# Query, key and value projections in fp32 in place of three fp16 products, with all lists of work ordered anew

### What is the reference?

```python
# first layer
h = relu(einsum('ts,bsh->bth', adj, x @ Wg0 + bg0))
h = relu(einsum('ts,bsh->bth', adj, h @ Wg1 + bg1))
for p in 1..4:                      # an LSTM over windows of p positions
    wins = h[:, :nw * p].reshape(B * nw, p, H)
    h[:, last position of each window] = lstm_last(Wih[p-1], Whh[p-1], bih[p-1], bhh[p-1], wins)
x = layernorm(x + h)
# second layer: attention with four heads of 32, masked by adj == 0
q, k, v = split(x @ W)
attn = softmax(q k^T / sqrt(32) + where(adj == 0, -inf, 0))
x = layernorm(x + attn v)
```

### What does the change do?

The turned x is copied out of PSUM by ScalarE as one fp32 tile, `x1_t`; the fp16 parts of it, and those of the projection weight, are gone, with VectorE's subtraction for every quad and the two set-up steps for the weight. A projection of a query or key quad is one fp32 matmul of 128 x 512 in place of three fp16 ones; a value quad is four fp32 matmuls of 128 x 128 in place of twelve fp16 ones. They wait for ScalarE's copy, and the bank of the turn is free after it. The weight has a tile of its own. The lists of all five engines are in a new order, with new banks. Of the lists only the first line of TensorE's is shown.

```diff
     "PE": """
...
-        0g00/0 0g10/1 0g01/2 0g11/3 0g02/4 0g12/5 0g03/6 0g13/7 0cA0/0 0g20/1 0g30/2 0cA2/3 0g21/4 0cA3/5 0g31/6
...
+        0g00/0 0g10/1 0g01/2 0g11/3 0g02/4 0g12/5 0g03/6 0g13/7 0cA0/0 0g20/1 0cA2/2 0g30/3 0g21/4 0cA3/5 0g31/6
...
-EMPTIED = {"s": "max_done", "e": "expo_done", "t": "mix_evac", "q": "mix_evac",
+EMPTIED = {"s": "max_done", "e": "expo_done", "t": "hi_done", "q": "mix_evac",
            "k": "mix_evac", "v": "mix_evac", "h": "mix_evac", "m": "mix_evac"}
...
-        wqkv_hi = sb("wqkv_hi", [P, 3 * D], F16)
-        wqkv_lo = sb("wqkv_lo", [P, 3 * D], F16)
...
-        x1t_hi = sb("x1t_hi", [P, 2, W], F16)
-        x1t_lo = sb("x1t_lo", [P, 2, W], F16)
+        x1_t = sb("x1_t", [P, 2, W], F32)
...
-        wqkv_sb = prob_t[:, 0, 0:3, :]
+        wqkv_sb = sb("wqkv_sb", [P, 3 * D], F32)
...
-            sp.dma_start(wqkv_sb, wqkv.rearrange("d (n e) -> d n e", n=3)).then_inc(wqkv_in, 16)
+            sp.dma_start(wqkv_sb[:], wqkv).then_inc(wqkv_in, 16)
...
                     if g == 0:
-                        pe.wait_ge(S["wqkv_lo_done"], 1)
-                    pe.wait_ge(S["mix_evac"], after("mix_evac", g, "t", q))
+                        pe.wait_ge(wqkv_in, 16)
+                    pe.wait_ge(S["hi_done"], after("hi_done", g, "t", q))
                     bank_free(g, letter, q)
                     c = slice(0, D) if kind == "query" else slice(D, 2 * D)
-                    three(bank(g, letter, q), wqkv_hi[:, c], wqkv_lo[:, c], x1t_hi[:, q % 2, :],
-                          x1t_lo[:, q % 2, :]).then_inc(S["mix_mm"], 1)
+                    pe.matmul(bank(g, letter, q), wqkv_sb[:, c], x1_t[:, q % 2, :], start=True,
+                              stop=True).then_inc(S["mix_mm"], 1)
...
                 for b in range(QB):
                     t = slice(b * T, (b + 1) * T)
-                    mm = three(bank(g, "v", q)[:, t], x1t_hi[:, q % 2, t], x1t_lo[:, q % 2, t],
-                               wqkv_hi[:, c], wqkv_lo[:, c])
+                    mm = pe.matmul(bank(g, "v", q)[:, t], x1_t[:, q % 2, t], wqkv_sb[:, c], start=True, stop=True)
...
-            def wqkv_high(g):
-                act.wait_ge(wqkv_in, 16)
-                act.activation(wqkv_hi[:].rearrange("p (n e) -> p n e", n=3), wqkv_sb, ACT.Copy).then_inc(S["wqkv_hi_done"], 1)
...
             def high(kind, letter):
                 def go(g, q):
-                    dst = x1t_hi[:, q % 2, :] if kind == "turn" else part[kind, "hi"][:, q, :]
+                    dst = x1_t[:, q % 2, :] if kind == "turn" else part[kind, "hi"][:, q, :]
                     act.wait_ge(S["mix_mm"], after("mix_mm", g, letter, q))
                     act.activation(dst, bank(g, letter, q), ACT.Copy).then_inc(S["hi_done"], 1)
...
-            def wqkv_low(g):
-                dve.wait_ge(S["wqkv_hi_done"], 1)
-                dve.tensor_tensor(wqkv_lo[:].rearrange("p (n e) -> p n e", n=3), wqkv_sb,
-                                  wqkv_hi[:].rearrange("p (n e) -> p n e", n=3), ALU.subtract).then_inc(S["wqkv_lo_done"], 1)
...
             def low(kind, letter):
                 def go(g, q):
-                    hi, lo = ((x1t_hi[:, q % 2, :], x1t_lo[:, q % 2, :]) if kind == "turn"
-                              else (part[kind, "hi"][:, q, :], part[kind, "lo"][:, q, :]))
+                    hi, lo = part[kind, "hi"][:, q, :], part[kind, "lo"][:, q, :]
                     dve.wait_ge(S["hi_done"], after("hi_done", g, letter, q))
                     dve.tensor_tensor(lo, bank(g, letter, q), hi, ALU.subtract).then_inc(S["mix_evac"], 1)
...
-                        "t": low("turn", "t"), "q": low("query", "q"), "k": low("key", "k"), "v": value_low,
+                        "q": low("query", "q"), "k": low("key", "k"), "v": value_low,
```

More of the change, by code:

```diff
@@ L78 @@
[L78 to L82, removed]
@@ new lines @@
+        0g22/7 0g32/1 0g23/2 0cB0/3 0g33/4 0cB2/6 0cB3/0 0cC0/7 1g00/1 0cC2/5 1g10/2 0cC3/4 1g01/6 0cE0/3 1g11/1
+        1g02/5 0cE2/0 0cE3/2 0cD0/7 1g03/6 0cD2/1 1g12/4 0cD3/5 1cA0/0 1g20/3 1cA2/1 1g13/6 1g21/2 1cA3/4 0cG0/7
+        1g30/3 0cG2/1 1g22/5 1g31/2 0cG1/6 1g23/0 0cG3/3 1cB0/4 1g32/1 1cB2/5 2g00/2 1cB3/6 1cC0/7 1g33/0 1cC2/1
+        2g01/5 1cC3/3 0cI0/2 2g10/4 0cI2/1 2g02/0 0cI3/5 1cE0/6 2g11/4 1cE2/1 2g03/2 1cE3/7 1cD0/0 1cD2/3 1cD3/1
+        2g20/5 0cK0/6 0cK2/2 2g12/3 0cK1/4 2g21/5 0cK3/0 1cG0/2 2g22/7 1cG2/4 2g23/5 1cG1/3 2g13/6 1cG3/1 0cM0/7
@@ new lines @@
+        3g00/0 0cM2/4 2g30/5 0cM1/3 3g01/2 0cM3/6 1cF0/0 3g02/4 1cF2/1 2g31/5 1cF3/3 0cO0/2 2g32/7 0cO2/4 0cO3/6
+        1cI0/1 2g33/0 1cI2/5 1cI3/7 0cF0/4 0cF2/2 0cF3/3 0cQ0/5 0cQ2/6 0cQ1/1 0cQ3/2 1cH0/4 1cH2/6 1cH1/1 1cH3/3
+        0cH0/5 0cH2/6 0cH1/1 3g10/7 0cH3/2 0cS0/4 0cS2/0 0cS1/6 3g11/1 0cS3/3 1cK0/5 3g12/7 1cK2/0 1cK1/6 1cK3/1
+        0cJ0/2 0cJ2/4 0cJ3/7 0cU0/0 0cU2/3 0cU1/6 0cU3/5 1cJ0/4 1cJ2/2 1cJ3/3 1cM0/1 1cM2/6 1cM1/7 1cM3/0 0cL0/2
+        0o0/4 0cL2/5 0o1/6 0cL1/4 0cL3/7 2cA0/5 2cA2/3 2cA3/1 1cL0/4 3g03/3 1cL2/2 1cL1/0 1cL3/6 0cN0/5 0t0/2
@@ new lines @@
+        0cN2/7 3g20/3 0cN1/0 0k0/2 0cN3/4 2cB0/7 0q0/3 2cB2/6 0t1/0 2cB3/2 1cO0/5 3g13/1 1cO2/6 0v0/3 1cO3/4
+        0cP0/7 0q1/0 0cP2/6 0k1/5 0cP3/2 2cE0/6 0s00/7 2cE2/5 2cE3/7 1cN0/4 0s01/2 1cN2/5 0s02/6 1cN1/0 0s03/2
+        1cN3/5 0cR0/6 0cR2/2 3g21/0 0cR1/4 0h0/2 0cR3/3 1cQ0/0 0s10/7 1cQ2/4 0s11/6 1cQ1/2 0s12/7 1cQ3/4 2cG0/5
+        0e00/2 2cG2/3 0s13/0 2cG1/6 0e01/7 2cG3/2 0cT0/4 0h1/3 0cT2/1 0v1/0 0cT1/7 3g22/6 0cT3/5 1cP0/3 3g30/1
+        1cP2/0 0e02/2 1cP3/6 1cS0/7 3g31/4 1cS2/1 0m00/0 1cS1/3 0e10/2 1cS3/5 0cV0/1 0e03/4 0e11/0 0cV2/6 3g32/2
@@ new lines @@
+        0cV1/3 0cV3/7 1cR0/4 1cR2/0 1cR1/2 0m01/5 1cR3/6 2cI0/3 0e12/1 2cI2/0 0o2/5 0o3/7 2cI3/2 2cC0/1 0m10/0
+        2cC2/4 0e13/5 2cC3/7 1cU0/4 3g23/3 1cU2/5 1cU1/6 1cU3/1 2cD0/5 2cD2/2 2cD3/7 2cK0/6 4g00/3 3g33/4 2cK2/2
+        0t2/0 2cK1/3 1o0/5 2cK3/1 0k2/2 0t3/4 1o1/0 2cF0/5 0m11/3 0q2/7 2cF2/6 0v2/0 2cF3/2 3cA0/6 0k3/7 3cA2/4
+        0q3/5 3cA3/3 2cM0/1 1t0/4 2cM2/7 0s20/2 2cM1/6 0s21/7 2cM3/4 2cH0/2 0s22/5 2cH2/6 0s23/7 2cH1/3 1q0/5
+        2cH3/1 3cB0/0 1k0/6 3cB2/7 0h2/3 3cB3/5 1cT0/2 0s30/4 1cT2/3 0s31/7 1cT1/6 0s32/1 1cT3/0 2cJ0/4 0s33/3
@@ new lines @@
+        2cJ2/7 0e20/6 2cJ3/5 3cE0/7 0e21/2 3cE2/6 1s00/4 3cE3/1 2cO0/3 2cO2/4 2cO3/6 1cV0/0 1cV2/7 1cV1/5 0h3/4
+        1cV3/3 2cL0/7 0v3/4 2cL2/5 1t1/0 1o2/3 1o3/5 2cL1/6 0e22/2 2cL3/3 3cC0/5 1s01/2 3cC2/6 1q1/1 3cC3/0
+        2cQ0/7 1k1/2 2cQ2/6 0m20/4 2cQ1/3 0e30/5 2cQ3/6 3cD0/1 1s02/5 3cD2/2 1s03/3 3cD3/4 2cN0/7 0e23/2 2cN2/5
+        4g01/0 2cN1/1 0e31/3 2cN3/5 3cG0/2 1h0/3 3cG2/4 0m21/0 3cG1/6 0e32/1 3cG3/3 3cF0/7 0m30/4 3cF2/0 4g02/5
+        3cF3/1 2cS0/6 1s10/2 2cS2/4 1s11/0 2cS1/5 1v0/7 2cS3/3 1t2/2 3cI0/4 4g10/0 3cI2/5 1k2/6 1q2/2 3cI3/7
@@ new lines @@
+        3cH0/0 0e33/1 4g03/5 3cH2/6 1e00/4 3cH1/2 1s12/3 3cH3/1 2cP0/5 1s13/6 2cP2/7 1e01/4 2cP3/3 2cU0/2 1h1/0
+        2cU2/6 0m31/4 2cU1/0 1v1/6 1m00/1 1t3/7 2cU3/5 4g11/0 1k3/4 2cR0/1 1q3/7 2cR2/6 4g12/3 2cR1/0 2o0/2
+        2cR3/4 4cA0/7 4g13/6 4cA2/5 2o1/3 4cA3/0 1e02/2 3cK0/1 1e03/5 3cK2/3 1e10/2 1s20/7 3cK1/4 1s21/5 3cK3/2
+        4g20/7 1s22/0 2cT0/5 4g21/3 2cT2/6 1s23/7 2cT1/0 1e11/4 2cT3/3 3cJ0/1 1v2/6 3cJ2/7 2t0/4 1h2/0 1v3/2
+        1m01/5 2k0/6 3cJ3/4 3cM0/0 1m10/7 3cM2/1 2t1/3 3cM1/5 1e20/6 3cM3/2 3cL0/7 1e12/1 1s30/4 1e13/3 1s31/6
@@ new lines @@
+        3cL2/5 2q0/0 3cL1/4 1s32/1 3cL3/3 2cV0/6 1e21/2 2cV2/5 4g30/0 2cV1/1 4g22/4 2cV3/2 4cB0/7 1m11/5 1s33/0
+        4g23/1 2k1/4 4cB2/3 1h3/6 4cB3/5 3cO0/0 4g31/1 3cO2/2 2o2/3 3cO3/4 3cN0/7 4g32/2 3cN2/1 1e22/3 3cN1/6
+        1m20/5 3cN3/1 4g33/2 5g00/3 1e30/0 1e23/6 1e31/5 4cE0/7 2o3/3 4cE2/0 2q1/2 2s00/5 4cE3/4 3cQ0/3 2s01/6
+        3cQ2/0 2s02/5 3cQ1/7 2s03/2 3cQ3/6 4cC0/0 2v0/5 4cC2/2 2t2/4 4cC3/1 5g10/2 2q2/5 2k2/7 3cP0/4 2v1/3
+        3cP2/0 2t3/2 3cP3/5 4cD0/7 5g01/6 4cD2/2 2h0/1 4cD3/0 4cG0/4 1m21/1 1m30/6 1e32/2 4cG2/5 1e33/1 2s10/7
@@ new lines @@
+        2k3/6 2q3/2 4cG1/1 2s11/7 4cG3/5 3cS0/3 2e00/6 3cS2/2 2s12/0 3cS1/1 5g02/7 1m31/4 3cS3/6 3cR0/2 5g03/0
+        3cR2/7 2e01/4 3cR1/1 5g11/3 3cR3/7 4cI0/5 2s20/4 5g20/1 4cI2/0 5g12/2 4cI3/3 4cF0/6 2s13/4 4cF2/1 2m00/2
+        4cF3/7 2h1/0 3cU0/4 5g21/5 3cU2/1 2s21/2 3cU1/0 2s22/6 3cU3/3 4cK0/5 2e10/2 4cK2/1 5g13/6 4cK1/0 2e02/7
+        4cK3/2 3cT0/4 3o1/1 3cT2/6 3o0/3 3cT1/7 2e03/0 3cT3/5 4cH0/1 5g22/6 4cH2/3 2s23/0 4cH1/7 2e11/4 4cH3/2
+        5cA0/6 2v2/5 5cA2/3 5g30/0 5cA3/4 3cV0/7 2m01/1 3cV2/3 2e12/5 3cV1/2 5g23/0 3cV3/6 5cB0/1 2h2/3 3t0/5
@@ new lines @@
+        5g31/2 5cB2/7 3q0/4 5cB3/0 4cM0/3 2s30/5 4cM2/2 2s31/7 4cM1/4 3o3/6 3o2/5 4cM3/1 3k0/2 2e13/7 2m10/6
+        4cJ0/5 2e20/4 4cJ2/0 2s32/3 4cJ3/7 2s33/2 5cC0/4 5g32/6 5cC2/3 2v3/0 5cC3/5 5cE0/6 5g33/3 2e21/2 2m11/0
+        5cE2/1 2h3/4 5cE3/7 2e22/2 3t1/4 2e23/1 4cL0/0 3s00/2 4cL2/6 3q1/3 2m20/4 4cL1/2 3k1/6 4cL3/5 5cD0/1
+        2e30/3 3s01/4 2e31/2 5cD2/7 3s02/6 5cD3/3 3s03/4 4cO0/2 3v0/0 4cO2/7 3v1/6 4cO3/4 5cG0/1 3s10/7 3h0/5
```

(106 more changed lines are left out.)

313 lines of the change are left out of this document (81 added, 232 removed).

### What does the profiler show before the change?

The page is one execution under the profiler, slowest core; times in us unless marked ns, Lnnn a source line. Parts: engine busy times, 40 slices in busy tenths (PEclk is TensorE's granted clock), DMA queues, the critical chain, the costliest instruction groups (busy, mean ns, idle before and its releaser), DMA issues.

```text
span 862.9 us, 20994 instructions
## 1 busy us (share of the span) xinstructions
PE 813.0 (94%) x7744; PEld 603.7 (70%) x7744; DVE 696.8 (81%) x1637; ACT 689.0 (80%) x1449; POOL 522.7 (61%) x986
## 2 busy tenths in 40 slices
...
DMA packets 101221, 71.19 MB, mean 82 GB/s; under 512 B 9216, under 2 KB 100224, under 8 KB 101120
## 3 DMA queue, kind: packets, MB, share of 16 engines
...
q10 hardware_dynamic: 1728, 1.05, 0.4%
...
## 4 chain that ended last, share of the span: by engine, by line
PE 74%; POOL 17%; DVE 4%; DMA 2%; issue 1%; ACT 1%; SPq 1%; ACTq 0%; POOLq 0%; DVEq 0%
PE ps L832 10%; PE ps L834 9%; PE ps L833 9%; PE ps L838 5%; PE ps L837 5%; PE ps L836 5%; POOL prob_t L744 5%; POOL prob_lo L747 4%; PE ps L807 4%; PE ps L811 3%; PE ps L809 3%; PE ps L805 3%; PE ps L897 2%; PE ps L894 2%; PE ps L923 2%; POOL x L762 2%
## 5 line engine op out<-in xcount | busy, mean ns | idle before, releaser
L982 ACT ACTIVATE ps<-ps,bias_half 128x256 f32<-128x256 f32 (+2 forms) x448 | 235.8, 536 | 60.9 <-PE ps L838 40.7
L744 POOL TENSOR_TENSOR prob_t<-prob_t,edge_t 128x512 int32<-128x512 int32 x112 | 142.8, 1275 | 97.2 <-ACT prob_t L1017 97.1
L832 PE MATMUL ps<-state_hi,w_hi 128*128 128x256 f16 (+2 forms) x528 | 162.7, 308 | 4.2 <-DVE run_lo L1124 1.9
L834 PE MATMUL ps<-state_lo,w_hi 128*128 128x256 f16 (+2 forms) x528 | 162.1, 307 | 0.0
L833 PE MATMUL ps<-state_hi,w_lo 128*128 128x256 f16 (+2 forms) x528 | 161.9, 307 | 0.0
L681 POOL TENSOR_TENSOR mean_sum<-stats 128x4 f32<-128x4 f32 x56 | 12.0, 214 | 181.6 <-DVE stats L1144 181.6
L747 POOL TENSOR_TENSOR prob_lo<-prob_t 128x512 f16<-128x512 f32 x112 | 116.6, 1041 | 8.8
L982 ACT ACTIVATE gate_g<-ps,bias 128x512 f32<-128x512 f32 (+2 forms) x176 | 100.4, 571 | 23.1 <-PE ps L838 13.5
L837 PE MATMUL ps<-run_hi,w_lo 128*128 128x256 f16 (+2 forms) x384 | 116.2, 303 | 0.0
L838 PE MATMUL ps<-run_lo,w_hi 128*128 128x256 f16 (+2 forms) x384 | 116.2, 303 | 0.0
L836 PE MATMUL ps<-run_hi,w_hi 128*128 128x256 f16 (+2 forms) x384 | 116.1, 302 | 0.0
...
## 6 DMA issues: line engine op xcount, KB each, us to landing
...
```

The costliest lines, as they stand in the source:

```text
L744: pool.tensor_tensor(bits, bits, edge_t[:, None, :].to_broadcast([P, HEADS, T]), ALU.mult).then_inc(S["prob_kept"], 1)
L832: pe.matmul(o, w_hi[:, 0, w, :], in_hi, start=True, stop=False)
L834: mm = pe.matmul(o, w_hi[:, 0, w, :], in_lo, start=False, stop=t == 0)
L982: act.activation(dst, gate_bank(g, u, i), ACT.Tanh, bias=bc[:, w:w + 1], scale=scale).then_inc(S["gate_act"], 1)
```

### How fast was the old version?

| | before |
|---|---|
| time, median of 3 runs (range) | 866.08 us (865.15 to 867.14) |
| profiled execution: its own time, and its span | 864.82 us, 862.9 us |
| mean granted TensorE clock | 0.98 |
| busy: PE, PEld, DVE | 813.0 us (94%), 603.7 us (70%), 696.8 us (81%) |
| busy: ACT, POOL | 689.0 us (80%), 522.7 us (61%) |
| chain that ended last: PE, POOL, DVE | 74%, 17%, 4% |

### What was expected?

The prediction took TensorE to bound the kernel where the change acts. 866 us plus 21.5 us more TensorE work, less 5.5 us coming back, gave 882 us, range 872 to 891.

### Did it help?

Change in run time: +1.4%.

| | before | after |
|---|---|---|
| time, median (range) | 866.61 us (865.15 to 867.56) | 878.91 us (878.40 to 879.88) |
| ratio, 95% interval | | 1.0139, 1.0111 to 1.0167 |
| profiled execution: its own time, and its span | 864.82 us, 862.9 us | 879.27 us, 877.5 us |
| TensorE busy, and idle in the span | 813.0 us, 49.9 us | 833.0 us, 44.5 us |
| VectorE busy | 696.8 us | 687.6 us |

The kernel after is 12.3 us slower by the medians. In the two profiled executions the span grows by 14.6 us: 20.0 us of work more on TensorE, and 5.4 us of idle time less.

What follows compares the result with a forecast made beforehand.

Steps and rivals of the forecast that it cites:

- TensorE bounds the kernel: Where the change acts, TensorE is the limit: busy for 577.0 of 580 us from 20 to 600 us.
- fp32 costs 0.22 us a value quad and 0.21 to 0.24 a query or key quad: In TensorE's projections: 32 times 0.22 us, 7.0 us, and 64 dearer query or key projections, 13.5 to 15.5 us.
- VectorE's 22 us are worth nearly nothing where TensorE is full: 32 subtractions of the turned x go, 21.8 us of VectorE's work; TensorE waited only 1.1 us for them.
- 5 to 6 us come back: Mostly at the kernel's end, with some idle time between 600 and 800 us filled: 5 to 6 us off.
- the last turns lose 0.7 us each on a path that waits: At the kernel's end, each last turn gets about 0.7 us shorter on a path that waits.
- dearer projections of the last group fall into idle time: At the kernel's end, the last group's dearer projections fall partly into TensorE's idle time; part of the 5 to 6 us.
- some idle time between 600 and 800 us is filled: TensorE loses 14.2 us there; filling some of it is part of the 5 to 6 us taken off.
- The new lists may move a few us either way: The engines' new lists may shift the time by a few us, faster or slower.
- The strongest way to the other side: After 600 us, new lists close 25 of TensorE's 40.7 us idle: about 862 us; faster by over 0.2% given 0.10.

### Why was the prediction right?

The forecast was 882 us (872 to 891), from 20 to 22 us more work on TensorE less 5 to 6 us; measured were 878.9 us. **The main cause is TensorE's stream: on an engine with hardly any idle time in the middle of the kernel, one fp32 product takes longer than the three fp16 ones it replaces. With the lists of before and without VectorE's subtraction, the kernel took 883.6 us with fp32 products and 867.4 us with three fp16 ones.**

- *TensorE bounds the kernel.* Right. Of the 580 us from 20 to 600 us TensorE was busy for 577.0 before and for 579.5 after.
- *fp32 costs 0.22 us a value quad and 0.21 to 0.24 a query or key quad, 20 to 22 us in all.* Right: 0.22 and 0.21, and TensorE's busy time went from 813.0 to 833.0 us. The forecast took the price from the fp32 matmuls of the graph layer in the kernel before, where four of 128 columns hold the stream for 0.89 us. 512 fp32 columns took four times as long as 512 fp16 ones (0.86 us against 0.65 / 3 = 0.22). The Trainium skill, on its page FP8 and Floating Point Precision, in the section TensorE Precision Notes, says that true fp32 takes four passes through the array; the trace agrees with the factor, though it shows a product as two records and not as four.
- *VectorE's 22 us are worth nearly nothing where TensorE is full.* Right. With the subtraction alone left out, VectorE was busy for 16.7 us less and the kernel took 867.4 us, 1.0010 of before (0.9991 to 1.0030). The 22 us are the lengths of the subtractions added up; in the whole change VectorE's busy time fell by 9.2 us only.
- *5 to 6 us come back: the last turns lose 0.7 us each on a path that waits, dearer projections of the last group fall into idle time, and some idle time between 600 and 800 us is filled.* The size was nearly right, not every source. With the lists of before, some 20 us more work made the kernel 16.0 us longer (883.6 us against 867.6), so 4 to 5 us came back. They came from the idle time that TensorE has before the last group's first turn, nearly all of it after 600 us: with fp32 in groups 0 to 6 alone, that stretch took 17.8 us more work and 13.1 us more time. The gain from the last turns did not come: leaving out the subtraction alone should have shown it, and the interval leaves it 0.8 us at most. What the last group hides stays open: with fp32 there alone, 2.6 us more work, the kernel took 867.7 us against 866.2 (ratio 1.0013, 0.9995 to 1.0031), and the interval has room for all hidden and for nothing hidden.
- *The new lists may move a few us either way.* They did. The fp32 products took 883.6 us with the old lists and 878.9 us with the new ones. The forecast gave the lists nothing, and these 4.7 us (by the ratios 4.4, with intervals that just overlap) put the result under 882 us; without them it would have lain a little above.
- *The strongest way to the other side, lists that close 25 us of idle time, for 862 us.* It didn't come: 5.4 us were closed in all. For fp16 products the new lists were slower, 870.4 us, 1.0037 of before (1.0012 to 1.0061), and TensorE waited 7.9 us for VectorE's subtraction there, against 1.1 us in the old ones. So leaving out the subtraction may well count in the new lists, where the projections stand closer behind the turn, but as a shorter path and not as work taken off VectorE; the new lists with fp16 products and no subtraction weren't measured, and the subtraction had been put into them by hand.
